# Expert sums accumulated transposed in PSUM, with the expert rows stationary and the one-hot moving

**Trace summary.** The page is one execution under the profiler, slowest core; times in us unless marked ns, Lnnn a source line. Parts: engine busy times, 40 slices in busy tenths (PEclk is TensorE's granted clock), DMA queues, the critical chain, the costliest instruction groups (busy, mean ns, idle before and its releaser), DMA issues.

```text
span 284.3 us, 4478 instructions
## 1 busy us (share of the span) xinstructions
PE 246.4 (87%) x1525; PEld 182.6 (64%) x1526; DVE 180.0 (63%) x482; ACT 116.4 (41%) x267; POOL 89.9 (32%) x80
## 2 busy tenths in 40 slices
PE   8289989986979767959889999999999999999850
PEld 3268856865577645424666777787777777777650
DVE  3699998798789986895933544444334444444284
ACT  3347678664325545514203333222333333323343
POOL 1589500592343340010057533333223330000013
PEclk9759999996999995968999999999999999999995
DMA  7950000019400022001024866566665664200004
GB/s 210 367 166 0 2 1 1 0 9 387 197 0 0 3 74 74 0 0 40 0 53 127 267 198 185 181 196 190 176 172 176 188 189 148 76 0 2 1 4 144
DMA packets 14641, 29.88 MB, mean 105 GB/s; under 512 B 2976, under 2 KB 8992, under 8 KB 14624
## 3 DMA queue, kind: packets, MB, share of 16 engines
q1 hardware_dynamic: 13088, 24.42, 26.1%
q0 software_dynamic: 1536, 5.24, 6.9%
HBM read 27.30 MB, written 2.36 MB: 104 GB/s over the span
## 4 chain that ended last, share of the span: by engine, by line
PE 58%; DVE 29%; ACT 5%; issue 4%; DMA 2%; SPq 1%; POOL 0%; DVEq 0%; ACTq 0%
PE bank L1262 22%; PE bank L1234 7%; PE bank L1252 7%; DVE cv_sb L754 4%; PE bank L1125 4%; PE bank L1114 3%; DVE st L674 3%; PE bank L1244 3%; PE bank L1223 3%; DVE sp_sb L774 2%; DVE nmr L690 1%; PE bank L1073 1%; DMA w_full<-in_w_in 1%; PE bank L1061 1%; DVE cv_sb L815 1%
## 5 line engine op out<-in xcount | busy, mean ns | idle before, releaser
L1262 PEld LDWEIGHTS bank<-y_parts,hot 128*128 128x128 f32 x480 | 58.9, 188 | 11.5 <-issue 11.2
L1262 PE MATMUL bank<-y_parts,hot 128*128 128x256 f32 x480 | 65.1, 288 | 0.0
L429 POOL DMA_INDIRECT sz_sb<-xf_rows,tok_u x32 | 36.4, 1138 | 69.0 <-DVE gate L991 48.5
L996 DVE TENSOR_SCALAR hot<-c_sb 128x1024 fp32r<-128x1024 f32 x32 | 24.2, 755 | 30.8 <-PE bank L1262 30.8
L642 ACT ACTIVATE sz_sb<-bank 128x128 f32<-128x128 f32 x32 | 8.9, 278 | 71.3 <-PE bank L1234 71.3
L981 DVE SCALAR_TENSOR_TENSOR y_parts<-bank,gate_s,y_parts 128x256 fp32r<-128x256 f32 x32 | 15.5, 484 | 29.0 <-ACT y_parts L630 29.0
L1061 PE MATMUL bank<-xT_high,w_high 128*128 128x512 f32 x56 | 23.7, 422 | 1.6 <-DVE xT_low L739 1.6
L1063 PE MATMUL bank<-xT_high,w_low 128*128 128x512 f32 x56 | 23.1, 413 | 0.0
L1062 PE MATMUL bank<-xT_low,w_high 128*128 128x512 f32 x56 | 23.0, 410 | 0.0
L754 DVE SCALAR_TENSOR_TENSOR cv_sb<-xi_sb,ch_sb,cv_sb 128x512 f32<-128x512 f32 x21 | 22.1, 1051 | 0.7
L1234 PE MATMUL bank<-ring,sz_sb 128*64 128x128 f32 x256 | 21.0, 285 | 0.0
(11 more groups left out here) (161 smaller groups left out, 452.4 us busy)
## 6 DMA issues: line engine op xcount, KB each, us to landing
ring<-in_w_exp SPq DMA_DIRECT2D x32, 512.0 KB, 3.7
w_full<-in_w_in SPq DMA_DIRECT2D x7, 256.0 KB, 5.4
x_sb<-in_x SPq DMA_DIRECT2D x4, 256.0 KB, 3.9
xf_rows<-xn_sb SPq DMA_DIRECT2D x2, 512.0 KB, 2.9
out_x<-x_sb SPq DMA_DIRECT2D x4, 256.0 KB, 2.2
wh_sb<-in_w_h2i SPq DMA_DIRECT2D x1, 512.0 KB, 6.8
wo_sb<-in_w_out SPq DMA_DIRECT2D x1, 512.0 KB, 7.6
su_sb<-in_w_su SPq DMA_DIRECT2D x1, 512.0 KB, 7.3
```

What stands on the lines that cost most here:

```text
L429: pool.indirect_dma_start(out=xg[:, j % RING, :], out_offset=None, in_=xf_dram, in_offset=bass.IndirectOffsetOnAxis(ap=tok_u[:, j:j + 1], ...
L996: v.tensor_scalar(hot[:, q % HOTS, :], token_no, tokf[:, bass.ds(it * RING + q, 1)], None, ALU.is_equal).then_inc(hot_ready, 1)
L1262: ins = t.matmul(total[i], hot[:, q % HOTS, P * i:P * (i + 1)], y_parts[:, q % 2, part, :], start=False, stop=False)
```

**Timings so far.**

- time, median of 3 runs: 285.75 us (285.16 to 287.02)
- span of the profiled execution: 284.3 us
- PE busy: 246.4 us (87%), 1525 instructions
- PEld busy: 182.6 us (64%)
- DVE busy: 180.0 us (63%)
- ACT busy: 116.4 us (41%)
- POOL busy: 89.9 us (32%)
- chain that ended last: PE 58%, DVE 29%, ACT 5%, issue 4%; the add line (L1262) alone 22%
- PE busy from 200 to 250 us (expert loop): 50.00 of 50.00 us, granted clock 1.00
- PE busy from 21.6 to 26.2 us (projection): 4.60 of 4.60 us, granted clock 1.00

**Reference program.**

```python
idx, wts = _router(x, gate_w, e_bias)                       # 6 of 64 experts per token
shared = _relu2(x @ shared_up_w.T) @ shared_down_w.T        # hidden size 512
# routed part: at most CAP = 64 tokens for each of E = 64 experts
xd = jnp.zeros((E, CAP + 1, D), x.dtype).at[e_flat, slot].set(x[tok])
h = _relu2(jnp.einsum('ecd,eid->eci', xd, w1))              # I = 128
yd = jnp.einsum('eci,edi->ecd', h, w2)
y_assign = yd[e_flat, slot] * gate
routed = jnp.zeros((T, D), x.dtype).at[tok].add(y_assign)
return shared + routed
```

**Change tried.** The sums are kept transposed: `total_T[h][k]` is one PSUM bank with 128 of the 256 features on the partitions and 512 tokens in the free dimension. In `add` the expert rows `y_parts` become the stationary operand and `hot` the moving one, 512 columns at a time; each half of `y_parts` is loaded once for each half of the tokens. The shared down product is likewise turned. At the end, the four banks are copied to SBUF (feature half 0 by ScalarE, half 1 by VectorE) and 16 transposes on TensorE write the totals to banks 0 to 3, token tile by token tile.

```diff
--- before.py
+++ after.py
@@ -162,6 +162,7 @@
         std = sb("std", [P, NT])
 
         hs_sb = xi_sb[:, :, 0:T]
+        tT_sb = xT_sb
         sz_flat = sz_sb[:, :, :].rearrange("p c t -> p (c t)")
         xg = sz_flat[:, 0:RING * ROW].rearrange("p (s d) -> p s d", s=RING)
         xgT = sz_flat[:, 2560:3072].rearrange("p (s n) -> p s n", s=2)
@@ -204,7 +205,8 @@
 
         bank = [ctx.enter_context(nc.psum_tensor(f"bank{n}", [P, 512], F32)) for n in range(8)]
 
-        total = [bank[4 + i // 2][:, D * (i % 2):D * (i % 2 + 1)] for i in range(NT)]
+        total_T = [[bank[4 + KD * h + k] for k in range(KD)] for h in range(2)]
+        total = [bank[i // 2][:, D * (i % 2):D * (i % 2 + 1)] for i in range(NT)]
 
         def rows(buf):
             return [buf[:, i, :] for i in range(NT)]
@@ -298,6 +300,8 @@
         y_high_ready = sem("y_high_ready")
         y_low_ready = sem("y_low_ready")
         added = sem("added")
+        sum_T_done = sem("sum_T_done")
+        left_T = [sem(f"left_T{k}") for k in range(KD)]
         sum_done = sem("sum_done")
         fin_ready = sem("fin_ready")
         fin_last = sem("fin_last")
@@ -650,6 +654,9 @@
                 y_high((n - 3) % RING, n - 3)
 
             a.preload_act_table(ACT.Sqrt)
+            for h in range(2):
+                act.wait_ge(sum_T_done, KD * h + 1)
+                a.activation(tT_sb[:, 0, HT * h:HT * (h + 1)], total_T[h][0][:], ACT.Copy).then_inc(left_T[0], 1)
             root(var, group(0))
             for g in range(NGR):
                 if g + 1 < NGR:
@@ -1007,6 +1014,9 @@
             for n in range(PAIRS - 3, PAIRS):
                 y_low(n % RING, n)
 
+            for h in range(2):
+                dve.wait_ge(sum_T_done, KD * h + 2)
+                v.tensor_copy(tT_sb[:, 1, HT * h:HT * (h + 1)], total_T[h][1][:]).then_inc(left_T[1], 1)
             dve.wait_ge(sum_done, 1)
             stats(total, 0)
             for g in range(NGR):
@@ -1115,15 +1125,14 @@
                                        xT_sb[:, k, HT * h:HT * (h + 1)], start=(k == 0), stop=(k == KD - 1))
                     ins.then_inc(up_s_done, 1)
 
-            def shared_down(first, last, chunks=range(SC)):
-
-                for i in range(first, last):
-                    pe.wait_ge(hs_ready, SC * (i // HI + 1))
-                    for m in chunks:
-
-
-                        t.matmul(total[i], hs_sb[:, m, P * i:P * (i + 1)], sd_sb[:, m, :],
-                                 start=(m == 0 and i % 2 == 0), stop=False)
+            def shared_down(first, last):
+
+                for n in range(first, last):
+                    hk, m = divmod(n, SC)
+                    h, k = divmod(hk, KD)
+                    pe.wait_ge(hs_ready, SC * (h + 1))
+                    t.matmul(total_T[h][k][:], sd_sb[:, m, P * k:P * (k + 1)], hs_sb[:, m, HT * h:HT * (h + 1)],
+                             start=(m == 0), stop=False)
 
             def spread(h, first, last):
 
@@ -1204,12 +1213,12 @@
             shared_up(5, 2 * SC)
             pe.wait_ge(sd_loaded, 16)
             pe.wait_ge(up_s_read, 2 * SC)
-            shared_down(0, NT - 4)
+            shared_down(0, 8)
 
             pe.wait_ge(ltab_ready, 1)
             t.matmul(bank[3][:, 0:PAIRS], ltab.rearrange("p b c -> p (b c)"), cst[:, C_PAIR:C_PAIR + PAIRS],
                      start=True, stop=True).then_inc(tokens_done, 1)
-            shared_down(NT - 4, NT - 2)
+            shared_down(8, 12)
 
 
 
@@ -1257,23 +1266,34 @@
 
                 pe.wait_ge(hot_ready, j + 1)
                 pe.wait_ge(y_low_ready, j + 1)
-                for i in range(NT):
+                for k in range(KD):
                     for part in range(2):
-                        ins = t.matmul(total[i], hot[:, q % HOTS, P * i:P * (i + 1)], y_parts[:, q % 2, part, :],
-                                       start=False, stop=False)
+                        for h in range(2):
+                            ins = t.matmul(total_T[h][k][:], y_parts[:, q % 2, part, P * k:P * (k + 1)],
+                                           hot[:, q % HOTS, HT * h:HT * (h + 1)], start=False, stop=False)
                 ins.then_inc(added, 1)
 
             def add_last():
 
                 pe.wait_ge(hot_ready, PAIRS)
                 pe.wait_ge(y_low_ready, PAIRS)
-                for i in range(NT):
-                    for q in (RING - 2, RING - 1):
-                        for part in range(2):
-                            end = i % 2 == 1 and q == RING - 1 and part == 1
-                            ins = t.matmul(total[i], hot[:, q % HOTS, P * i:P * (i + 1)], y_parts[:, q % 2, part, :],
-                                           start=False, stop=end)
-                    if i % 2:
+                for h in range(2):
+                    for k in range(KD):
+                        for q in (RING - 2, RING - 1):
+                            for part in range(2):
+                                ins = t.matmul(total_T[h][k][:], y_parts[:, q % 2, part, P * k:P * (k + 1)],
+                                               hot[:, q % HOTS, HT * h:HT * (h + 1)], start=False,
+                                               stop=(q == RING - 1 and part == 1))
+                        ins.then_inc(sum_T_done, 1)
+
+            def turn_back(h):
+
+                for k in range(KD):
+                    pe.wait_ge(left_T[k], h + 1)
+                for i in range(HI * h, HI * (h + 1)):
+                    for k in range(KD):
+                        ins = t.transpose(total[i][:, P * k:P * (k + 1)], tT_sb[:, k, P * i:P * (i + 1)], ident)
+                    if i % GT == GT - 1:
                         ins.then_inc(sum_done, 1)
 
             def expert_steps(it, last=False):
@@ -1285,8 +1305,7 @@
                     up(it, q)
                     if type(it) is int and it == 0 and q < 4:
 
-                        i, m = NT - 2 + q // 2, SC // 2 * (q % 2)
-                        shared_down(i, i + 1, range(m, m + SC // 2))
+                        shared_down(12 + q, 13 + q)
                     for lag, step in ((1, turn), (2, down), (3, add)):
                         if q >= lag or type(it) is not int or it:
                             step((q - lag) % RING, it * RING + (q - lag))
@@ -1301,6 +1320,8 @@
             add(RING - 3, PAIRS - 3)
             down(RING - 1, PAIRS - 1)
             add_last()
+            turn_back(0)
+            turn_back(1)
 
 def kernel(L0_attn_x, L0_attn_w_norm, L0_attn_W_in, L0_attn_w_conv, L0_attn_dt_bias, L0_attn_A_log, L0_attn_W_h2i,
            L0_attn_W_out, L0_ffn_gate_w, L0_ffn_e_bias, L0_ffn_w1, L0_ffn_w2, L0_ffn_shared_up_w,
```

**Predicted.** The prediction took TensorE to set the pace in the expert loop, with the end of the kernel also on the path. A 1.5 us loop gain and a 3.4 us later start of statistics gave +1.9 us, about 287.4 us, range 284.7 to 289.3.

**Outcome.** The kernel now needs 0.72% more time.

The changed kernel takes 287.71 us (median of 9 runs, 286.31 to 289.18) against 285.26 us before: ratio 1.0072, 95% interval 1.0038 to 1.0106. The ratio is an estimate over all the runs; the quotient of the two medians is 1.0086, inside the interval. The profiled execution has a span of 285.6 us against 284.3 us.

The account below looks back on a forecast made before the run.

Parts of the forecast that it names:

- the two terms that make it up: Expert loop: 1.5 us saved over 31 pairs; end of kernel: statistics 3.4 us later; sum +1.9 us.
- TensorE sets the pace in the loop, so only its own time counts.: Expert loop: a pair takes 3.75 us, set by TensorE; what VectorE or the transfers do beside it does not count.
- Half as many weight loads gain almost nothing, as they run beside the matmuls.: Loop's adds: 1.89 us becomes 1.85 us; 0.05 us taken per pair, about 1.5 us for 31 pairs.
- The shared down products keep their columns and their place; nothing is taken for them.: Shared expert's down products: same columns and same place after the change, so no gain or loss was counted.
- Statistics begin some 4.65 us after the first load, 3.4 us later.: After the last add's first load: statistics at 4.65 us instead of 1.25 us, with the chain behind them unchanged.
- The two terms named for it: Before statistics: 16 matmuls of 0.23 us (3.7 us), then VectorE's last copy out of PSUM (0.7 us).
- The 512-column matmul may cost 0.215 us, and the kernel then takes 283.9 us.: Strongest opposite case, in the loop: 0.17 us saved a pair, 5.3 us in all; no chance of its own given.

**Why the prediction was right.**

287.4 us was predicted (284.7 to 289.3, most likely within 1%); 287.71 us was measured, ratio 1.0072. The mechanism was right; that the two times lie only 0.3 us apart is in part luck. The forecast of +1.9 us on 285.75 us is 287.65 us, not 287.4; the two terms that make it up come to +2.26 us in the profiles instead of +1.9; and all the runs give +2.05 us by the ratio and +2.45 us by the medians.

**Main cause.** The kernel is 2.05 us slower by the ratio (0.0072 of 285.26 us) because statistics can begin only 4.63 us after the last add's first load instead of 1.25 us: +3.38 us on the path, against a gain of 1.12 us in the whole expert loop. Of the 3.38 us, 2.75 us are matmuls that the statistics used to overlap (the sixteen of the last add end 4.00 us after its first load), and 0.63 us is spent from there behind VectorE's second copy. With the loop changed and the totals not turned back, the kernel took 0.9955 of the time before; with the turning back put behind the old loop, 1.0114. The two measured shares, -0.0045 and +0.0114, add up to +0.0069, close to the 1.0072 measured for the change; their intervals (0.9923 to 0.9987, 1.0062 to 1.0165) are wide, so the sum alone proves little; the stages of the timelines do.

**"TensorE sets the pace in the loop, so only its own time counts."** Held. It was busy 50.00 of 50.00 us from 200 to 250 us before, and the 0.04 us that the add became shorter shows in the step (3.75 to 3.71 us).

**"Half as many weight loads gain almost nothing, as they run beside the matmuls."** Held: weight loads lost 18.5 us of busy time in the whole kernel, and the loop 1.12 us. The size of the gain was a little overstated: 0.05 us a pair for 31 pairs, 1.5 us in all, was taken, where the prediction's own spacings gave 0.04 us (1.89 less 1.85). There are 30 adds between the first and the last, and 1.12 / 30 = 0.037 us was measured. These are the rows of matmuls before, of an add in the loop and of the last add:

```profile
225.90 2.17 PE L1262 MATMUL bank<-y_parts,hot 128*128 128x256 f32 x16
...
269.86 4.03 PE L1274 MATMUL bank<-y_parts,hot 128*128 128x256 f32 x32 [1.19 <-DVE y_parts L981]
```

Sixteen more matmuls of 256 columns make the last add 1.86 us longer than a loop's add (4.03 - 2.17), and in the changed kernel eight more of 512 columns make it 1.82 us longer (3.95 - 2.13). So the piece of 512 costs 0.228 us and two of 256 cost 0.232 us. With the loop's pieces of 256 columns put back and the expert rows still stationary, the loop was 1.15 us longer again. Whether the gain is a cost of the matmul or of its weight load is not shown, as their counts change together.

The Trainium skill (TensorE: Matmul & The Clock Gate, Back-to-back issue gap) gives, for matmuls by themselves at full clock, a spacing of the columns over the clock plus about 2.5 ns, by which eight matmuls fewer would be an estimated 0.02 us an add and 512 columns an estimated 0.216 us. These traces agree in kind but show more, 0.037 us an add and 0.228 us for 512 columns with a weight load for each, and the measurement decides.

**"The shared down products keep their columns and their place; nothing is taken for them."** Held: from the first of them to the first add it is 21.88 us before and 21.91 us after.

**"Statistics begin some 4.65 us after the first load, 3.4 us later."** Held: 4.63 and 3.38 us. The two terms named for it, 3.7 us of matmuls and 0.7 us of copy, make only 4.4 us, and 0.25 us of the 4.65 us had no term. The trace has it in the matmuls: the row of the sixteen lasts 3.95 us and that of a loop's eight 2.13 us, so some 0.3 us come on top of 0.228 us for each. The step that mattered was to ask what the old order overlapped. Before, the banks were finished one after another, and VectorE took the first two tiles while TensorE still added the others; the 13.2 us behind were already VectorE's and ScalarE's, so a later start moves the end one for one (13.22 and 13.23 us). Transposed, a token tile needs both feature halves, both copies and a turn, and the turn stands behind the whole sum in TensorE's order. In the chain of waits the transposes themselves are not there: sixteen matmuls (3.97 us) and VectorE's second copy (0.69 us) are. Turning the first half back before the last four matmuls began the statistics 0.97 us sooner, of which 0.68 us reached the end of the span.

**"The 512-column matmul may cost 0.215 us, and the kernel then takes 283.9 us."** This other side did not come: 0.228 us was measured, as the 0.23 us between the starts of two such matmuls in the projection had said.

**What to carry to other kernels.**

Where weight loads already run beside the matmuls, fewer and wider matmuls of the same number of columns gained little here: 4096 columns took 1.86 us in 16 pieces and 1.82 us in 8. A layout that must be turned back at the end is to be charged with the delay of the first consumer, not with the busy time of the added instructions: here 3.38 us, of which 2.75 us is lost overlap and 0.63 us the added copy, while the sixteen transposes (2.10 us busy) are not on the path as the kernel stands. Cut both traces at the same events before comparing times, since a gain and a loss in different stages can hide each other in the total.

**What the hardware showed that was not expected.**

The stretch before the loop, whose engines run the same code up to the shared expert's down product, moved by up to 3 us between profiled executions: the first add started at 158.47 us before, at 157.50 us in the changed kernel and at 155.44 us with the tail put on the old loop. TensorE's granted clock differs there. The first fence is the kernel before, the second the changed one: TensorE's timeline around the matmuls that find each token's place among its expert's slots, then busy time and granted clock (the 1.00 or 0.50 behind POOL) from 125 to 130 us.

```profile
124.70 1.70 PE L1194 MATMUL bank<-sel_b,ones_b 128*128 128x448 bf16 x7 [3.37 <-DVE sel_b L929]
126.21 3.76 PE L1114 MATMUL bank<-xT_sb,su_sb 128*128 128x512 f32 x4
...
125.00:130.00 5.00, 5.00 (x13) 2.40 (x12) 2.63 (x6) 0.00 (x0) 1.04 (x1) 0.50 0.24 56
```

```profile
125.58 0.93 PE L1203 MATMUL bank<-sel_b,ones_b 128*128 128x448 bf16 x7
126.34 1.96 PE L1124 MATMUL bank<-xT_sb,su_sb 128*128 128x512 f32 x4
...
125.00:130.00 5.00, 3.90 (x18) 2.06 (x19) 4.04 (x9) 1.30 (x3) 1.04 (x1) 1.00 0.12 28
```

Before, TensorE had stood idle for 3.37 us ahead of these matmuls; behind that the clock was 0.50 (1.2 of 2.4 GHz), and four matmuls took 3.76 us where they took 1.96 us in the changed kernel, which had been idle for 1.60 us there and whose clock was 1.00. The changed kernel had its own slow stretch earlier: 0.69 from 115 to 120 us, against 1.00 before. With the tail put on the old loop TensorE stood idle for 3.21 us at the same place, the clock stayed at 1.00 and the four matmuls took 1.96 us; what makes it fall in one execution and not in another is not shown. The transposes behind the four matmuls, from whose results the list of tokens is made, start at 129.77 us before with no wait of their own, and at 129.04 us in the changed kernel. So a difference of a microsecond between two single profiles in the front of this kernel says nothing of a change in its loop.
